# Rotated attention in a stage of its own, with a native float32 product of values and probabilities

## The chip, the cores and the metric

One core of a Trainium2 chip runs the whole kernel. The metric is device time in microseconds (us). The engines are TensorE (PE; its weight loads are listed as PEld), VectorE (DVE), ScalarE (ACT), GpSimd (POOL) and SyncE (SP), which issues most transfers. Each works through its own queue in order; semaphores tie them together.

## What is computed

A chain of eight blocks on x of 8 x 128 tokens of 512 features, each added to x: an attention with a bias, a gated feed-forward block with scaled weights, an attention on latents, a low-rank block, a linear attention, another low-rank block, the rotated attention of this case, and a mixture of experts. The rotated attention is:

```python
q = (query @ wq).reshape(bs, s, 32, 128).transpose(0, 2, 1, 3)
k = (key @ wk).reshape(bs, s, 8, 128).transpose(0, 2, 1, 3)
v = (value @ wv).reshape(bs, s, 8, 128).transpose(0, 2, 1, 3)
q = _rope(q)                        # x * cos + rot * sin, rot = [-x2, x1]
k = _rope(k)
qg = q.reshape(bs, 8, 4, s, 128)
scores = jnp.einsum('bhgqd,bhkd->bhgqk', qg, k) / scale      # scale = sqrt(128)
masked = jnp.where(mask[:, None, None].astype(bool), scores, -1000000000.0)
w = jax.nn.softmax(masked, axis=-1)
out = jnp.einsum('bhgqk,bhkd->bhgqd', w, v)
return out.transpose(...).reshape(bs, s, 4096) @ wo
```

Its query is the layer norm of x, its keys and values come from the context. There are 8 batches of 128 tokens, 32 query heads and 8 heads of keys and values.

## The kernel before

The blocks are grouped into six phases that run one after another (`PHASES`): `first_attention_phase`, `swiglu_phase`, `attention_phase` with the description `L1`, `middle_phase`, `attention_phase` with `L3`, and `experts_phase`. Each phase has its own tiles and semaphores and ends with a barrier. The change touches the fifth. x, the normed and turned x (`G.xn`), the context (`G.ctx`) and the eight banks of PSUM (`G.ps`) are shared.

Most float32 products are made as three passes: a tile is kept as a high half (rounded to fp32r) and a low half (the rest), and `product` (line 60) multiplies high by high (L64), low by high (L67) and high by low (L68). Some products are native float32: scores in `L3` (L535), transposes, and the values times probabilities of `first_attention_phase` (L1369).

`attention_phase` with `L3` works through 8 groups (one head of keys and values and four of queries each), in a hardware loop. In a group the 1024 tokens are two halves, a and b, of four batches. The steps of a group are written out by hand as an order string; every engine walks the same string and does its part of each step. Steps: K, V, Q (projections, 12 passes of 128x512; V gives turned values), U (turns the values back), S (scores of one head for four batches, 4 native products of 128x128), E (exponentials on ACT), N (reciprocal of the sums on DVE, division of the probabilities on GpSimd), T (turns the probabilities of a head), A (values times probabilities of one batch, four heads, 128x512), O (output projection of a batch, 12 passes, added into x by DVE), W0 to W9 (a piece of weights for wo, or of the next group's wq, wk, wv: ACT rounds it to the high half, L636, GpSimd subtracts for the low half, L455). aHK and aHQ in the string are dropped when it is read.

For K and Q, DVE multiplies by cosines and sines (L709, L712) and GpSimd adds (L467). After T, ACT copies and rounds the turned probabilities (L654), DVE makes their low half (L787); U likewise (L623, L742). After S, DVE adds the mask (L764), takes the negated maximum (L770) and scales it (L773); the exponential applies the scale. After A, ACT rounds the heads (L659), DVE makes their low half (L793). Projections use PSUM banks 0 and 1, S banks 2 and 3, T bank 4, A banks 5 and 6, O bank 7.

Ahead of the first group, `Norm` normalises the eight tiles of x (L193 on ACT, L138 on DVE), PE turns them all (L220), and GpSimd prepares the first weights: it rounds the four pieces of wq (L76) and makes the six low halves (L445); ACT rounds wk and wv (L615). PE begins the first K only after all of wq and wk is ready (`pe.wait_ge(w_ready, g * NP + N_QK)`).

Of the kernel before, what the change touches and what calls it, by code (L numbers as in the profile page):

```python
# [19 lines left out]
F32, F32R = mybir.dt.float32, mybir.dt.float32r  # L20
BF16, I32, U32, U8 = mybir.dt.bfloat16, mybir.dt.int32, mybir.dt.uint32, mybir.dt.uint8
ALU, ACT, AX = mybir.AluOpType, mybir.ActivationFunctionType, mybir.AxisListType

P = 128
B = 8
D = 512
C = D // P
TOK = B * P
HALF = TOK // 2
HB = B // 2  # L30
EPS = 1e-5
MASKED = -1e30
# [27 lines left out]
def product(nc, out, wt, x, first, last, begun=None):  # L60


    (wh, wl), (xh, xl) = wt, x
    ins = nc.tensor.matmul(out, wh, xh, start=first, stop=False)  # L64
    if begun is not None:
        ins.then_inc(begun, 1)
    nc.tensor.matmul(out, wl, xh, start=False, stop=False)  # L67
    return nc.tensor.matmul(out, wh, xl, start=False, stop=last)  # L68
# [10 lines left out]
def at(pair, *index):  # L79
    return pair[0][index], pair[1][index]  # L80


ALL = slice(None)


def tile_stats(nc, G, tile):


    return nc.vector.bn_stats(G.stats[:, tile, :], G.x[:, tile, :])
# [871 lines left out]
def experts_phase(nc, G, d, out):  # L961
# [6 lines left out]
    with ExitStack() as ctx:  # L968
# [94 lines left out]
        def _(v):  # L1063
# [47 lines left out]
    bias=False, mask=None, rope=False,  # L1111
    order="aK0 aK1 aQ0 aV0 aS0 aE0 aN0 aQ1 W0 aQ2 aS1 aT0 aE1 aN1 aQ3 aS2 aE2 aU0 aN2 aV1 aT1 aS3 bK0 W1 bK1 "
          "aE3 aT2 aN3 W2 bQ0 bQ1 W3 bS0 aU1 aT3 bE0 bQ2 bN0 aA0 bS1 bE1 aA1 aO0 bS2 aA2 aO1 aA3 bN1 bE2 bT0 "
          "bQ3 bN2 W4 W5 bV0 bS3 bT1 bE3 bU0 bV1 bN3 bT2 aO2 W6 bU1 bT3 aO3 bA0 W7 bA1 bO0 bA2 bO1 W8 W9 bA3 "
          "bO2 bO3")
L3 = Attention(
    "l3", groups=8, dh=128, shared_kv=True, on_latents=False, scale=float(1 / np.sqrt(np.float32(128))),
    bias=False, mask="float", rope=True,
    order="aK0 aHK0 aQ0 W0 aHQ0 aQ1 aHQ1 aQ2 aV0 aHQ2 aS0 aE0 aQ3 aHQ3 aS1 aU0 aN0 aS2 aE1 W1 bV0 aN1 aS3 aT0 "
# [3 lines left out]


FIRST_GROUP = (
# [11 lines left out]
def in_steps(order):  # L1137
    out = []
    for word in order.split():
        half, name = ("ab".index(word[0]), word[1:]) if word[0] in "ab" else (0, word)  # L1140
        out.append((half, name[0], int(name[1:])))
    return out


def first_attention_phase(nc, G, d):
# [443 lines left out]
def middle_phase(nc, G, d):  # L1589
# [304 lines left out]
                    tile_stats(nc, G, n)  # L1894


PHASES = [
    lambda nc, G, d, out: first_attention_phase(nc, G, d),
    lambda nc, G, d, out: swiglu_phase(nc, G, d),
    lambda nc, G, d, out: attention_phase(nc, G, d, L1),  # L1900
    lambda nc, G, d, out: middle_phase(nc, G, d),
    lambda nc, G, d, out: attention_phase(nc, G, d, L3),
    lambda nc, G, d, out: experts_phase(nc, G, d, out),
]

# [1 line left out]
def build_program(nc, d, out):  # L1907
    with ExitStack() as ctx:
# [8 lines left out]
        G.ps = ctx.enter_context(nc.psum_tensor("ps", [P, 8, 512], F32))  # L1917
        for phase in PHASES:
            phase(nc, G, d, out)
# [73 lines left out]
```

## Time and profile before

| | us |
|---|---|
| median of 3 runs | 2537.45 (2536.03 to 2539.08) |
| profiled execution, time | 2537.16 |
| profiled execution, span of the core | 2535.5 |

| engine | busy us | share of span |
|---|---|---|
| PE | 2397.6 | 95% |
| DVE | 1142.2 | 45% |
| ACT | 911.6 | 36% |
| POOL | 873.4 | 34% |

The rotated attention stands in the stretch from about 1672 us to 2328 us of the span. In the views of the trace, times are counted from the start of the span. PE's matmuls are pipelined: the duration of one (0.39 us for 128x512) is longer than the distance to the next, so steps are priced by the distance between starts. A native float32 product of two matrices shows as two records.

### The profile page before, as it was taken

What the parts mean: (1) busy time and instruction counts of PE and PEld (TensorE: products, weight loads), DVE (VectorE), ACT (ScalarE), POOL (GpSimd) and SP (SyncE); (2) the same over time, 40 slices, a digit from 0 to 9 for tenths busy, and PEclk for the clock granted to TensorE, in tenths of its full rate; (3) what the DMA queues carried; (4) which work ended last, traced back from release to release, by engine and by line L of the source; (5) the groups of instructions that cost most, each with busy time, mean ns of one, the idle gap of its engine ahead of it and who ended that gap; (6) DMA issues with size and microseconds to landing.
All of it is one profiled execution on the core that took longest, in us unless ns stands there. A gap on an engine that the chain in (4) does not pass through costs nothing. (4 is left out here: it accounts for less than half of the span.)

```text
span 2535.5 us, 34388 instructions
## 1 busy us (share of the span) xinstructions
PE 2397.6 (95%) x11680; PEld 1923.6 (76%) x11680; DVE 1142.2 (45%) x1942; ACT 911.6 (36%) x2388; POOL 873.4 (34%) x660
## 2 busy tenths in 40 slices
PE   7999999999999979998999998979999999997999
PEld 5888888888888868886777776657777777776787
DVE  6322323232222344435443444566766567666322
ACT  5533344343334321114444543534433344333000
POOL 3323131331313067752322321134544345333441
PEclk9999999999999989998999999989999999999999
DMA  4111020210201032301100001121101111001111
GB/s 145 54 35 57 14 70 12 58 46 25 62 8 54 0 121 94 99 33 38 29 12 22 21 4 44 69 61 38 34 24 33 37 37 33 25 21 30 50 46 41
DMA packets 56961, 110.09 MB, mean 43 GB/s; under 512 B 7632, under 2 KB 12240, under 8 KB 56784
## 3 DMA queue, kind: packets, MB, share of 16 engines
q1 hardware_dynamic: 51440, 93.96, 12.6%
q0 software_dynamic: 3024, 11.01, 1.2%
q10 hardware_dynamic: 2448, 4.52, 0.5%
q8 instruction: 24, 0.39, 0.1%
q14 instruction: 25, 0.20, 0.0%
HBM read 107.37 MB, written 2.10 MB: 43 GB/s over the span
## 5 line engine op out<-in xcount | busy, mean ns | idle before, releaser
L64 PE MATMUL ps<-l_wo_hi,l_heads_hi 128*128 128x512 f32 (+1 forms) x640 | 260.0, 406 | 26.6 <-DVE all_x L800 16.7
L64 PE MATMUL ps<-all_xn_hi,l_wq_hi 128*128 128x512 f32 (+1 forms) x640 | 258.5, 404 | 0.0
L67 PE MATMUL ps<-all_xn_hi,l_wq_lo 128*128 128x512 f32 (+1 forms) x640 | 252.3, 394 | 0.0
L68 PE MATMUL ps<-all_xn_lo,l_wq_hi 128*128 128x512 f32 (+1 forms) x640 | 252.2, 394 | 0.0
L68 PE MATMUL ps<-l_wo_lo,l_heads_hi 128*128 128x512 f32 (+1 forms) x640 | 250.4, 391 | 0.0
L67 PE MATMUL ps<-l_wo_hi,l_heads_lo 128*128 128x512 f32 (+1 forms) x640 | 250.1, 391 | 0.0
L462 POOL TENSOR_TENSOR l_probs<-l_probs,l_recip 128x512 f32<-128x512 f32 (+1 forms) x96 | 127.3, 1326 | 313.4 <-DVE l_recip L778 313.4
L1281 POOL TENSOR_TENSOR l_probs<-l_probs,l_recip 128x512 f32<-128x512 f32 x64 | 66.7, 1042 | 483.2 <-DVE l_recip L1563 483.0
L64 PEld LDWEIGHTS ps<-l_wo_hi,l_heads_hi 128*128 128x128 f32 (+1 forms) x640 | 120.2, 188 | 66.4 <-issue 29.0
L64 PE MATMUL ps<-all_ctx_hi,l_wk_hi 128*128 128x512 f32 (+1 forms) x352 | 145.3, 413 | 8.3 <-POOL l_wk_lo L445 8.3
L1553 DVE TENSOR_TENSOR l_probs<-ps,l_bias 128x512 f32<-128x512 f32 x64 | 44.2, 691 | 219.3 <-PE ps L1353 219.2
L68 PEld LDWEIGHTS ps<-all_xn_lo,l_wq_hi 128*128 128x128 f32 (+1 forms) x640 | 116.6, 182 | 32.1
L68 PEld LDWEIGHTS ps<-l_wo_lo,l_heads_hi 128*128 128x128 f32 (+1 forms) x640 | 120.1, 188 | 26.8
L67 PE MATMUL ps<-all_ctx_hi,l_wk_lo 128*128 128x512 f32 (+1 forms) x352 | 140.4, 399 | 0.0
L68 PE MATMUL ps<-all_ctx_lo,l_wk_hi 128*128 128x512 f32 (+1 forms) x352 | 140.4, 399 | 0.0
L67 PEld LDWEIGHTS ps<-all_xn_hi,l_wq_lo 128*128 128x128 f32 (+1 forms) x640 | 116.9, 183 | 28.2
L64 PEld LDWEIGHTS ps<-all_xn_hi,l_wq_hi 128*128 128x128 f32 (+1 forms) x640 | 116.8, 183 | 28.2
L67 PEld LDWEIGHTS ps<-l_wo_hi,l_heads_lo 128*128 128x128 f32 (+1 forms) x640 | 120.5, 188 | 22.4
L659 ACT CAST l_heads_hi<-ps 128x512 fp32r<-128x512 f32 (+1 forms) x96 | 56.2, 585 | 224.3 <-PE ps L68 223.5
L800 DVE TENSOR_TENSOR all_x<-all_x,ps 128x512 f32<-128x512 f32 x96 | 65.9, 686 | 130.3 <-PE ps L68 130.3
L467 POOL TENSOR_TENSOR l_q<-l_straight,l_crossed 128x512 f32<-128x512 f32 x64 | 82.6, 1291 | 108.9 <-DVE l_crossed L712 108.9
L645 ACT ACTIVATE l_probs<-l_probs,l_neg_max 128x128 f32<-128x128 f32 x256 | 99.8, 392 | 54.4 <-DVE l_neg_max L773 54.1
(270 smaller groups left out, 5789.9 us busy)
## 6 DMA issues: line engine op xcount, KB each, us to landing
l_stage<-in_l_wq SPq DMA_DIRECT2D x64, 256.0 KB, 2.6
l_stage<-in_l_wo SPq DMA_DIRECT2D x64, 256.0 KB, 2.6
glu_scales<-in_glu_scale SPq DMA_DIRECT2D x21, 512.0 KB, 4.1
glu_stage<-in_glu_w POOLq DMA_DIRECT2D x21, 512.0 KB, 5.0
l_stage<-in_l_wv SPq DMA_DIRECT2D x40, 256.0 KB, 2.6
l_stage<-in_l_wk SPq DMA_DIRECT2D x40, 256.0 KB, 2.6
moe_stage<-in_experts SPq DMA_DIRECT2D x32, 256.0 KB, 2.6
l_stage<-in_l_wq SPq DMA_DIRECT2D x16, 192.0 KB, 2.4
```

Source lines behind the costliest of these rows:

```text
L64: ins = nc.tensor.matmul(out, wh, xh, start=first, stop=False)
L67: nc.tensor.matmul(out, wl, xh, start=False, stop=False)
L68: return nc.tensor.matmul(out, wh, xl, start=False, stop=last)
L462: nc.gpsimd.tensor_tensor(pj, pj, recip[:, n, :].unsqueeze(2).to_broadcast([P, HB, NK]), ALU.mult).then_inc(probs_ready, 1)
L467: nc.gpsimd.tensor_tensor(rotated_to(kind, n), straight[:, m % 2, :], crossed[:, m % 2, :], ALU.add).then_inc(rotated_out, 1)
L645: last = nc.scalar.activation(dst, src, ACT.Exp, bias=neg_max[:, n, b:b + 1], scale=A.scale, accum_out=sums[:, n, b:b + 1])
L659: nc.scalar.copy(heads[0][:, m % HEAD_RING, :], G.ps[0:dh, HEAD + m % HEAD_BANKS, :]).then_inc(heads_hi, 1)
L800: nc.vector.tensor_tensor(x, x, G.ps[:, OUT, :], ALU.add).then_inc(added, 1)
L1281: nc.gpsimd.tensor_tensor(pj, pj, recip[:, n, :].unsqueeze(2).to_broadcast([P, HB, P]), ALU.mult).then_inc(probs_ready, 1)
L1553: step(nc.vector.tensor_tensor(pj, sc, bias[:, n, :].unsqueeze(1).to_broadcast([P, HB, P]), ALU.add))
```

## The change

The description `L3` and its order string go; `last_attention_phase` takes the place of `attention_phase(nc, G, d, L3)`. It has its own code, built like `first_attention_phase`:

- The values and the turned probabilities stay float32 in one tile each; A is one native product of 128x512. ACT only copies after T and U, and DVE does nothing there.
- The scale is multiplied into cosines and sines for Q, once (`q_cos`, `q_sin`); the maximum isn't scaled any more, nor the exponential.
- T and A take turns in banks 4 and 5 (`turn_bank`), O in banks 6 and 7, and O's wait on `added` has a credit of two.
- The first group has an order of its own. Its norm is in the order: M (moments and root), X0 to X3 of each half (ACT norms a tile, PE turns it, ACT rounds, DVE makes the low half), Y0 to Y5 (first weights, wk and wv first, rounded on ACT, low half on GpSimd), G (mask). K, V and U of both halves stand ahead of the first Q. All eight tiles are normed on ACT.
- The other groups have a new order string. Waits on PE name the last reader of a bank (`bank_read`, `bank_turned`); `K` waits only for wk, `V` for wv, `Q` for all.
- Code: first group, a loop over six groups, last group, on ACT, DVE and GpSimd; first group and a loop over seven on PE.

```diff
-L3 = Attention(
-    "l3", groups=8, dh=128, shared_kv=True, on_latents=False, scale=float(1 / np.sqrt(np.float32(128))),
-    bias=False, mask="float", rope=True,
-    order="aK0 aHK0 aQ0 W0 aHQ0 aQ1 aHQ1 aQ2 aV0 aHQ2 aS0 aE0 aQ3 aHQ3 aS1 aU0 aN0 aS2 aE1 W1 bV0 aN1 aS3 aT0 "
-          "aE2 aN2 bK0 aE3 aN3 aT1 bHK0 bQ0 W2 aT2 bHQ0 bQ1 aT3 bHQ1 bQ2 aA0 W3 bHQ2 bQ3 bS0 aA1 bS1 bE0 aO0 "
-          "bHQ3 bN0 aA2 bS2 W4 bE1 aO1 bN1 aA3 bT0 W5 bS3 bE2 bN2 bT1 bE3 bN3 aO2 bT2 W6 bU0 W7 bT3 aO3 bA0 "
-          "bA1 W8 bO0 bA2 bO1 bA3 bO2 bO3 W9")
+LAST_FIRST_GROUP = (
+    "aM0 Y0 aX0 Y1 Y2 aX1 aK0 Y3 Y4 aX2 aX3 aV0 bX0 aU0 Y5 bV0 aG0 bK0 aQ0 aQ1 bX1 aS0 aQ2 bX2 aS1 bU0 bX3 aQ3 aE0 "
+    "aN0 aE1 aE2 W0 aS2 aN1 bQ0 aN2 aS3 bQ1 aT0 bQ2 W1 bS0 aN3 aT1 aE3 aT2 bQ3 aT3 W2 bS1 aA0 W3 bS2 aA1 bE0 bE1 "
+    "bS3 bN0 aA2 aO0 aO1 bE2 aA3 bE3 bN1 bN2 bN3 bT0 aO2 W4 bT1 bT2 bT3 aO3 bA0 bA1 bO0 bA2 W5 W6 bA3 bO1 W7 bO2 W8 "
+    "bO3 W9 ")
+LAST_GROUPS = (
+    "aQ0 aK0 aQ1 aQ2 aS0 aV0 W0 aS1 aU0 aE0 aQ3 aE1 aN0 aN1 aS2 W1 bV0 aS3 aE2 W2 aE3 aN2 aT0 aN3 bQ0 aT1 bK0 W3 "
+    "aT2 aT3 bQ1 aA0 aA1 bU0 bS0 bQ2 bS1 bE0 aO0 bE1 bS2 bN0 W4 bN1 bQ3 aA2 aO1 bE2 bS3 bN2 aA3 bE3 bN3 bT0 aO2 bT1 "
+    "W5 bT2 W6 bT3 aO3 bA0 W7 bA1 W8 bO0 W9 bA2 bA3 bO1 bO2 bO3 ")
...
+    PROJ, SCORE, TURN, OUT = 0, 2, 4, 6
+    P_RING, H_RING = 4, 2
...
+        @block.sync
+            for n in range(NY):
+                load(0, NJ + n, n)
+                if n == 0:
+                    sp.dma_start(cos[:], d["cos"]).then_inc(table_in, 16)
+                    sp.dma_start(sin[:], d["sin"]).then_inc(table_in, 16)
+                if n == NY - 2:
+                    sp.dma_start(mask_raw.rearrange("p (b k) -> p b k", b=B), d["l3_mask"].rearrange("b q k -> q b k")
+                                 ).then_inc(mask_in, 16)
...
+        @block.tensor
+                    if kind in TURNED:
+                        if kind in ("K", "V"):
+                            pe.wait_ge(w_ready, g * NW + ("K", "V").index(kind) + 1)
+                        if kind == "Q" and n == 0 and half == 0:
+                            pe.wait_ge(w_ready, g * NW + NY)
+                        if at_start and kind == "Q" and n == 0:
+                            pe.wait_ge(xn_out, HB * (half + 1))
+                        job(g, steps, half, kind, n)
...
+                    elif kind == "A":
+                        bank_turned(g, steps, (half, kind, n))
+                        pe.wait_ge(turned_out, g * HEADS + NJ * (half + 1))
+                        pe.wait_ge(v_ready, g * 2 + half + 1)
+                        nc.tensor.matmul(G.ps[:, turn_bank(steps, (half, kind, n)), :], v[:, half, n * dh:(n + 1) * dh],
+                                         probsT[:, :, n * P:(n + 1) * P], start=True, stop=True).then_inc(headed, 1)
...
+        @block.scalar
+                        if kind == "V":
+                            nc.scalar.copy(valuesT[:], bank).then_inc(values_out, 1)
+                        else:
+                            nc.scalar.copy(v[:, half, :], bank).then_inc(v_ready, 1)
...
+                    elif kind == "T":
+                        a.wait_ge(turned, g * HEADS + i + 1 + P_RING)
+                        nc.scalar.copy(probsT[:, n, :], G.ps[:, turn_bank(steps, (half, kind, n)), :]).then_inc(turned_out, 1)
...
+        @block.vector
+                if steps is FIRST and m == 0:
+                    dve.wait_ge(table_in, 32)
+                    nc.vector.tensor_scalar(q_cos[:], cos[:], SCALE, None, ALU.mult).then_inc(scaled, 1)
+                    nc.vector.tensor_scalar(q_sin[:], sin[:], SCALE, None, ALU.mult).then_inc(scaled, 1)
...
-    lambda nc, G, d, out: attention_phase(nc, G, d, L3),
+    lambda nc, G, d, out: last_attention_phase(nc, G, d),
```

## Rows read from the trace of the kernel before

**Rows 1.** The page, busy time: us (share of the span) and instructions.

```profile
PE 2397.6 (95%) x11680; PEld 1923.6 (76%) x11680; DVE 1142.2 (45%) x1942; ACT 911.6 (36%) x2388; POOL 873.4 (34%) x660
```

**Rows 2.** Stretches: us, then busy by engine PE, PEld, DVE, ACT, POOL, clock, DMA.

```profile
1769.75:1849.51 79.76, 75.17 (x369) 60.46 (x368) 51.77 (x88) 30.68 (x95) 33.93 (x28) 1.00 0.12 33
1849.51:1929.28 79.77, 75.17 (x369) 60.45 (x368) 51.77 (x88) 30.68 (x95) 33.94 (x28) 1.00 0.11 33
1688.31:1769.75 81.44, 76.82 (x369) 61.76 (x369) 51.09 (x87) 30.06 (x94) 35.21 (x29) 0.98 0.15 42
...
352.40:461.46 109.06, 107.43 (x545) 89.65 (x544) 31.30 (x56) 43.42 (x120) 29.11 (x24) 1.00 0.14 41
1669.50:1688.31 18.81, 6.85 (x34) 6.10 (x33) 11.68 (x29) 10.25 (x17) 11.10 (x9) 0.73 0.50 151
```

**Rows 3.** Timeline of PE, second group: start us, us, then the instruction.

```profile
1809.81 0.39 PE L64 MATMUL ps<-all_xn_hi,l_wq_hi 128*128 128x512 f32 x1
1810.04 0.40 PE L67 MATMUL ps<-all_xn_hi,l_wq_lo 128*128 128x512 f32 x1
...
1811.21 1.05 PE L535 MATMUL ps<-l_k,l_q 128*128 128x128 f32 x8
1812.02 0.48 PE L64 MATMUL ps<-l_probsT_hi,l_v_hi 128*128 128x512 f32 x1
1812.34 0.39 PE L67 MATMUL ps<-l_probsT_hi,l_v_lo 128*128 128x512 f32 x1
```

**Rows 4.** Timeline of PE, near the end of that group.

```profile
1829.50 0.66 PE L551 MATMUL ps<-all_ident,l_probs 128*128 128x128 f32 x4 [0.96 <-DVE l_probsT_lo L787]
1829.91 0.48 PE L64 MATMUL ps<-l_wo_hi,l_heads_hi 128*128 128x512 f32 x1
...
1832.52 0.39 PE L68 MATMUL ps<-l_wo_lo,l_heads_hi 128*128 128x512 f32 x1
1832.75 0.39 PE L64 MATMUL ps<-l_probsT_hi,l_v_hi 128*128 128x512 f32 x1
...
1833.43 0.39 PE L64 MATMUL ps<-l_probsT_hi,l_v_hi 128*128 128x512 f32 x1
...
1834.99 0.50 PE L64 MATMUL ps<-l_wo_hi,l_heads_hi 128*128 128x512 f32 x1 [0.72 <-DVE l_heads_lo L793]
```

**Rows 5.** Waits of PE, 1769.75 to 2248.35: total us, times, longest.

```profile
PE ps L551 <- DVE l_probsT_lo L787: 11.7, 18, 1.0
PE ps L64 <- DVE all_x L800: 10.0, 24, 0.9
PE ps L64 <- DVE l_heads_lo L793: 4.3, 6, 0.7
```

**Rows 6.** Timeline of PE in the middle phase, native products.

```profile
1600.33 3.60 PE L1735 MATMUL ps<-mid_w,mid_xT 128*128 128x512 f32 x8
1603.76 0.60 PE L1712 MATMUL ps<-all_ident,mid_h 128*128 128x128 f32 x4
```

**Rows 7.** Groups by line and form of DVE, 1769.75 to 1849.51: busy us, mean ns.

```profile
L787 DVE TENSOR_TENSOR l_probsT_lo<-ps,l_probsT_hi 128x512 fp32r<-128x512 f32 x8 | 5.5, 685 | 1.0 <-ACT l_probsT_hi L654 0.7
...
L773 DVE TENSOR_SCALAR l_neg_max<-l_neg_max 128x4 f32<-128x4 f32 x8 | 2.4, 304 | 0.3
```

**Rows 8.** Timelines of PE, of GpSimd and of ACT, start of the phase.

```profile
1676.12 6.33 PE L220 MATMUL ps<-all_ident,l_probs 128*128 128x128 f32 x32 [6.10 <-ACT l_probs L193]
1688.31 0.79 PE L64 MATMUL ps<-all_ctx_hi,l_wk_hi 128*128 128x512 f32 x1 [5.86 <-POOL l_wk_lo L445]
1688.90 0.63 PE L67 MATMUL ps<-all_ctx_hi,l_wk_lo 128*128 128x512 f32 x1
1689.32 0.63 PE L68 MATMUL ps<-all_ctx_lo,l_wk_hi 128*128 128x512 f32 x1
...
1675.99 1.04 POOL L76 TENSOR_TENSOR l_wq_hi<-l_stage,all_zero 128x512 fp32r<-128x512 f32 x1 [64.64 <-DMA l_stage<-in_l_wq]
...
1675.25 1.52 ACT L193 ACTIVATE l_probs<-all_x,l_ln_shift,l_ln_rstd 128x512 f32<-128x512 f32 x2 [0.47 <-DVE l_ln_shift L172]
```

331 lines of the change are left out of this document (added).

## The prediction

> **What bounds the kernel now.** I read the page's list of busy time first: TensorE (PE) is busy for 95% of the span, no other engine for half of it [rows 1]. Then the stretches of the rotated attention: its groups repeat with one period, 79.76 us, at the full clock, PE busy for 75.17 of it [rows 2]. So a group costs what PE's queue costs, plus the holes in it. Last the timeline of PE inside one group, which prices each kind of step by the distance between starts, and the holes.
>
> - A projection step (Q, K, V) is 12 passes, 0.233 us apart: 2.80 us [rows 3]. An output step (O) is 12 passes 0.23 apart: 2.76 [rows 4].
> - S (scores): 0.81 [rows 3]. T (turning the probabilities), and U like it: 0.41, from 1829.50 to 1829.91. A (values times probabilities), three passes: 0.68, from 1832.75 to 1833.43 [rows 4].
>
> One group has 12 projections, 8 O, 8 S, 8 T, 2 U, 8 A: 33.6 + 22.1 + 6.5 + 4.1 + 5.4 = 71.7 us bare. The period is 79.76, so 8.1 us are holes and the short delays when a product follows a short step. The waits view of six groups says whose they are: T waits for the low half of the turned probabilities that VectorE (DVE) makes, with one bank to turn into (11.7 us in 18 waits); O waits for DVE's addition into x, with one output bank (10.0); O waits for the low half of the heads (4.3) [rows 5]. The largest hole in the timeline, 0.96 us ahead of the T at 1829.50, is of the first sort [rows 4].
>
> **The change, part by part.**
>
> *A: one native product for three passes.* Removed: 8 x 0.68 us a group. Added: 8 native float32 products of 128x512. The trace has this very form in the stage before: L1735 issues 4 such products as 8 records, at 1600.33, and the transposes behind them start at 1603.76; (1603.76 - 1600.33)/4 = 0.86 us each [rows 6]. So one native product is dearer than three passes, by 0.18 us: 1.4 us a group, 11.5 us over 64. I take 0.86 whole; the bounds are 0.86 (products that follow one another) and 0.96 (with an entry of 0.1, as the first A pass after an S at 1812.02 has, 0.32 to the next where 0.23 is usual [rows 3]). The Trainium skill, "TensorE: Matmul & The Clock Gate", section "Back-to-back issue gap", has a matmul of 512 columns at the full clock at about 216 ns. Applied to the native product as one instruction, this would make the change a gain of about 0.47 us each, 30 us in all; the trace disagrees, since each product is two records that take 0.43 us.
>
> *DVE's work that goes.* The low half of the turned probabilities (8 x 0.69 us a group) and the scaling of the negated maximum (2.4 us a group) [rows 7], with the low half of the values. None of it is on PE's queue; its worth is the holes. T no longer waits for DVE, only for ScalarE's (ACT) copy, and it gets a second bank, though shared: T had bank 4 alone and A banks 5 and 6, now both take turns in 4 and 5; O has banks 6 and 7 in place of 7 alone. The scale is put into a second pair of tables for Q, made once: two instructions of 128x128, hidden ahead of the first Q rotation.
>
> *What the holes become.* No row shows the new order, but the first attention stage is staged in the same way: shared T/A banks, two output banks, native A, probabilities undivided. Its period is 109.06 us [rows 2] for 24 projections, 8 O, 16 S and A of 0.81, 8 T: 67.2 + 22.1 + 13.0 + 3.3 = 105.6 bare; 3.5 over bare. Along the new order, with DVE's rotation 2.1 us, GpSimd's addition 1.3, ACT's copies 0.6, I find small waits in five places: the fourth S on its rotated Q (0.2), the first T on its division (0.3), the third S of the second half (0.2), the last T on ACT's copy (0.5), the first O after the pair bA0 bA1, where A to O takes 2.24 us now [rows 4] and about 2.4 after, against 1.7 of cover (0.7). That is 1.9, and about 1.2 of entries: 3.1. I take 3.3, between the two. Bounds: 1.2 (entries alone) and 8.1 (as now).
> New period: 71.7 + 1.4 + 3.3 = 76.4 to 76.5; I take 76.5. Against 79.76 that is -3.26, over the 7 groups behind the first: -22.8 us.
>
> *The first group and the norm ahead of it.* Now PE turns the eight normed tiles from 1676.12 (6.33 us), then is idle for 5.86 until the low half of the keys' weights, because GpSimd does four roundings and six low halves in one chain from 1675.99, and it starts the keys at the lower clock: 0.42 us between passes at 1688.90 and 1689.32, where 0.23 is the rate at full clock [rows 8]. From 1676.12 to the first pass of the second group (1769.75) it is 93.6 us. After: ACT does all roundings and all normed tiles, and K and V, which need only the context, stand between the transposes. The sum: 71.7 + 1.4 + 3.3, eight turned tiles at 0.41 (3.3), low clock at the start, and waits at the start. The low clock: granted 0.73 on average in the stretch 1669.50 to 1688.31 [rows 2], which covers the transposes at 0.2 us each and the idle time behind them; in the new order PE starts equally cold, and two tiles and about seven passes of K fall in that time: 2 x 0.4 + 7 x 0.2 = 2.2. The waits: ACT needs 0.76 us per normed tile [rows 8], 0.6 per copy, 0.6 per rounding, so the second tile, K0 (GpSimd's low half, 1.3), U0 (ACT's copy) and the first S (rotation) wait; I take 2.5, with bounds 0 and 5.9 (today's idle time). Sum 84.4, so -9.2; with the bounds -12 to -6. Each queue: Sync loads wk and wv ahead of wq, tables behind the first, mask behind the fifth; these are off PE's path since the mask is needed only at the first S. GpSimd loses four roundings, DVE four normed tiles, ACT gains both (4 x 0.6 + 4 x 0.8 = 5.6 us), spread over some 17 us in which it has about 14 us of work. In the steady groups ACT and GpSimd do what they did.
>
> The Trainium skill, the same page, section "Part 1: The HAM clock gate", says that the array is throttled by default and activity releases it. The trace agrees: 0.42 us a pass after the idle 5.86 us, 0.23 later. By it, waits at the start that keep PE idle would be paid twice, as the last rival below has it from rows.
>
> *The end.* The last group keeps its additions and statistics; nothing is late there that is not now.
>
> **Sum.** -22.8 - 9.2 = -32.0 us. The profiled execution took 2537.16 us, its span 2535.5; the median of the three runs is 2537.45. Forecast: span 2503.5, time 2505.5.
>
> **The rivals.**
> 1. *The holes stay in part.* The single banks go, but the new shared T/A ring makes its own. For it: ACT's copy of T stands in its queue behind exponentials of 1.6 us for a head. Against: the first stage runs with the same ring at 3.5. If half of the difference stays, the period is 78.9: -6 - 6.8 (the first group less by the same 2.4) = -13, 2524.5. Chance 0.13.
> 2. *Slower: heads come late to the shared ring.* Each A frees its bank only when DVE has made the heads' low half, in a queue with rotations and scores. If each of the 8 A steps then held PE for one DVE instruction (0.69), a group would be 76.5 + 5.5 = 82.0: 7 x 2.2 - 9.2 + 5.5 = +12, 2549. It decides from a mean wait of 0.5 us per A: (32/64). For it: the dearer product leaves PE with 11.5 us to win back first, and O waits for heads now [rows 5]. Against: two steps always stand between an A and the next user of its bank, except in the tail. Chance 0.06.
> 3. *Nearly no holes.* Entries alone, 1.2 over bare: period 74.3, -38 - 11 = -49, 2488. Chance 0.06.
> 4. *A native product at the price of one pass* (0.23 against 0.68), from the skill's gap in the sentence above: in rows, 64 x (0.86 - 0.23) = 40 less than my forecast, 2465. The two records of 0.43 [rows 6] speak against it. Chance 0.01.
> 5. *The start brings nothing.* ACT's longer chain keeps PE idle as long as now, and the lower clock lasts until V is through: the first group gains only 3.3 as the others: 2511. It lies in the range. Chance 0.10, with the forecast's own 0.64.
>
> That the change does not do what it says is no rival with a time: only the records of A would differ.
>
> **Chances and range.** The forecast and rival 5 (2495 to 2518) hold 0.74. The range 2492 to 2521 adds half of rival 1 and the edge of rival 3; its ends are periods of 74.9 and 78.3 with the first group at -12 and -6. A measurement of this kernel tells about 0.2% (5 us) from no change: 2532.4 to 2542.5. Faster 0.92, same 0.03, slower 0.05.
>
> **What would show it.** In the new profile: A as two records some 0.43 us apart, 0.86 in sum; a group period near 76.5 in the stretches; no wait of T for DVE, hardly any of O for x; DVE's busy time lower by about 8 us a group; the first K pass near 1678 rather than 1688. I am wrong if the period is over 78.3 or under 74.9, or if PE idles over 6 us in all between the first transpose and the first Q.

## The result and the profile after

| | us |
|---|---|
| before, median of 4 runs | 2537.24 (2536.03 to 2539.08) |
| after, median of 4 runs | 2504.9 (2503.84 to 2505.28) |
| ratio | 0.9871, 95% interval 0.9854 to 0.9888 |
| profiled execution after: time, span | 2505.07, 2503.4 |

The forecast was 2505.5 us, the span 2503.5. The stretches of the changed kernel answer to [rows 2]; the first begins with the first transpose of the phase, the others with the first pass of a group. The columns are those of [rows 2].

```profile
1676.23:1761.67 85.44, 81.53 (x393) 63.71 (x393) 48.38 (x81) 42.87 (x116) 41.50 (x34) 0.98 0.21 63
1761.67:1838.17 76.50, 75.36 (x360) 59.17 (x361) 42.86 (x70) 28.97 (x94) 33.75 (x28) 1.00 0.14 41
1838.17:1914.54 76.37, 75.21 (x361) 59.04 (x360) 43.04 (x70) 28.97 (x94) 33.79 (x28) 1.00 0.12 34
```

The group's period fell from 79.76 to 76.4 us, though PE is as busy as before in it (75.2 for 75.17): the dearer product took the place of holes. DVE lost 8.9 us a group. Over seven periods that is 7 x 3.36 = 23.5 us. From the first transpose to the second group it is 85.4 for 93.6, or 8.2 us. Together 31.7 of the 32.1 by which the span fell. Of the 8.2 us, 3.4 are the shorter group itself; the start itself gives 4.8.

The waits of PE for other engines in six groups, 1761.67 to 2220.13, answer to [rows 5] (total us, times, longest):

```profile
PE ps L64 <- DVE l_heads_lo L2302: 3.3, 6, 0.5
PE ps L2124 <- POOL l_q L2039: 1.6, 6, 0.3
PE ps L2132 <- ACT l_probsT L2209: 1.4, 6, 0.2
PE ps L64 <- POOL l_wq_lo L2025: 0.2, 1, 0.2
```

The two longest entries of before are gone: T (11.7) and O for x (10.0). What is left sums to 6.5 us for 26.0.

The timeline of PE near the end of a group answers to [rows 4]:

```profile
1818.44 1.04 PE L2132 MATMUL ps<-all_ident,l_probs 128*128 128x128 f32 x8
1819.71 0.66 PE L2132 MATMUL ps<-all_ident,l_probs 128*128 128x128 f32 x4 [0.24 <-ACT l_probsT L2209]
...
1822.98 1.88 PE L2139 MATMUL ps<-l_probsT,l_v 128*128 128x512 f32 x4
1825.40 0.50 PE L64 MATMUL ps<-l_wo_hi,l_heads_hi 128*128 128x512 f32 x1 [0.54 <-DVE l_heads_lo L2302]
```

Two native products are four records. Where other steps follow at once they can be priced: two stand from 1795.86 to the U at 1797.58, 0.86 us each. Both holes that the order leaves at the end of a group are in view: the last T waits for ACT's copy, the first O for the low half of the heads.

```profile
1795.86 1.88 PE L2139 MATMUL ps<-l_probsT,l_v 128*128 128x512 f32 x4
1797.58 0.60 PE L2088 MATMUL ps<-all_ident,l_valuesT 128*128 128x128 f32 x4
```

The timeline of PE at the start of the phase answers to [rows 8]:

```profile
1676.23 1.11 PE L2116 MATMUL ps<-all_ident,l_probs 128*128 128x128 f32 x4 [5.92 <-ACT l_probs L2165]
1677.65 1.11 PE L2116 MATMUL ps<-all_ident,l_probs 128*128 128x128 f32 x4 [0.30 <-ACT l_probs L2165]
1678.41 0.77 PE L64 MATMUL ps<-all_ctx_hi,l_wk_hi 128*128 128x512 f32 x1
1678.99 0.63 PE L67 MATMUL ps<-all_ctx_hi,l_wk_lo 128*128 128x512 f32 x1
...
1680.27 0.42 PE L67 MATMUL ps<-all_ctx_hi,l_wk_lo 128*128 128x512 f32 x1
1680.53 0.40 PE L68 MATMUL ps<-all_ctx_lo,l_wk_hi 128*128 128x512 f32 x1
```

The first K pass starts at 1678.41 instead of 1688.31, and passes are 0.23 us apart from 1680.5 on. All four projections of K and V from the context are over before the first Q at 1693.28, where in the kernel before only one was, at 1692.77.

### The profile page after: what moved, and what is told of

Same layout as the page of the kernel before. It is cut to its first block and busy times, and to the rows that moved or that the text cites. A ratio compares the mean times of both kernels' runs of the same rounds, so it can differ in the third digit from the quotient of the medians.

```text
span 2503.4 us, 33680 instructions
## 1 busy us (share of the span) xinstructions
PE 2396.9 (96%) x11616; PEld 1910.7 (76%) x11616; DVE 1072.1 (43%) x1796; ACT 905.7 (36%) x2390; POOL 867.5 (35%) x656
## 5 line engine op out<-in xcount | busy, mean ns | idle before, releaser
L462 POOL TENSOR_TENSOR l_probs<-l_probs,l_recip 128x1024 f32<-128x1024 f32 x32 | 60.6, 1895 | 231.7 <-DVE l_recip L778 231.7
L64 PE MATMUL ps<-l_wv_hi,all_ctx_hi 128*128 128x512 f32 x256 | 106.6, 416 | 10.2 <-POOL l_wv_lo L1255 9.9
L67 PE MATMUL ps<-l_wv_hi,all_ctx_lo 128*128 128x512 f32 x256 | 102.6, 401 | 0.0
```

Source lines behind the costliest of these rows:

```text
L462: nc.gpsimd.tensor_tensor(pj, pj, recip[:, n, :].unsqueeze(2).to_broadcast([P, HB, NK]), ALU.mult).then_inc(probs_ready, 1)
```

## The experiments

Theory 1 is that of the prediction: PE's queue bounds the phase; the native product is dearer, and the gain comes from holes (T's, O's) and from the start. The main rival is that the native product itself, or the load it takes off DVE, brings the gain. All edits but one are made to the changed kernel. A period is the distance between the first passes of two groups.

### One part alone, in the kernel before

```diff
 # attention_phase, for L3: v and probsT are one float32 tile each
-                                last = product(nc, bank, at(v, ALL, s, slice(n * dh, (n + 1) * dh)),
-                                               at(probsT, ALL, s, ALL, cols), s == 0, s == NS - 1)
+                            last = nc.tensor.matmul(bank, v[:, 0, n * dh:(n + 1) * dh], probsT[:, :, cols],
+                                                    start=True, stop=True)
 # ACT copies after T and U; VectorE's low halves (L742, L787) go
```

> The kernel before, with one part of the change alone: values and probabilities stay float32 in one tile, A is one native product, and VectorE makes no low halves after T and U; order, banks, start and scaling as before. Theory 1: PE pays 64 x 0.18 = 11.5 us more, and the holes of T (2.6 us a group, three of them) close, 21 us in all: about 10 us less than before, 2524 to 2532 us. Rival (with the old order the time of VectorE only moves to other waits, so the dearer product stands alone): 2549 us. Rival of the change's words (the native product brings the whole gain): 2505 us.

Measured: 2527.74 us (2525.82 to 2528.71) beside 2537.81, ratio 0.9958 (0.9946 to 0.9971). Its period and waits of PE (1770 to 2240, six groups):

```profile
1771.32:1849.85 78.53, 75.90 (x361) 59.08 (x360) 44.86 (x78) 30.37 (x95) 33.87 (x28) 1.00 0.12 33
```

```profile
PE ps L551 <- POOL l_probs L462: 5.7, 6, 1.0
PE ps L64 <- DVE all_x L805: 5.2, 6, 0.9
PE ps L64 <- DVE l_heads_lo L798: 3.3, 6, 0.5
```

The period is 78.5 for 79.8: the waits of T for DVE are gone, one for the division (1.0 us) has come in their place, and O's waits for x are half of what they were, at one place a group in place of four. So this part is worth 10 us, as theory 1 had it, by way of the holes and in spite of the product's price. It is not the whole gain: both rivals (2549 and 2505 us) fall.

### Three passes again, in the new order

```diff
-        nc.tensor.matmul(G.ps[:, turn_bank(...), :], v[:, half, n * dh:(n + 1) * dh],
-                         probsT[:, :, n * P:(n + 1) * P], start=True, stop=True).then_inc(headed, 1)
+        product(nc, G.ps[:, turn_bank(...), :], at(v, ALL, half, slice(n * dh, (n + 1) * dh)),
+                at(probsT, ALL, ALL, slice(n * P, (n + 1) * P)), True, True).then_inc(headed, 1)
 # v and probsT are pairs; VectorE makes their low halves at the steps U and T
```

> The changed kernel with A as before: probabilities and values split into high and low halves, low halves on VectorE, three passes in place of the one native product; all the rest (banks, order, start) as changed. Theory 1 (PE's queue bounds the stage, the native product is dearer by 0.18 us, and the holes went because T got a second bank and the order is new): 64 x 0.18 = 11.5 us less on PE, VectorE's 10 low halves a group cost at most 6 us in holes: 2493 to 2500 us. Rival (the holes of T went because VectorE no longer makes low halves): the holes of T return, 2.6 us a group, +21 us, so 2514 us or more.

The second run leaves the low halves away and gives the rounded tiles to all three passes (the product is then three times too large and lacks the low parts):

> As the run with three passes, but no low halves are made: the product takes the rounded halves three times, so the part of the values and probabilities below fp32r is left out of the result. It separates the product's price on PE from VectorE's work. Theory 1: 64 x 0.18 us less than the changed kernel, 2493 us. Rival (a native product runs beside something that hides its length): no change, 2505 us. The difference to the run with low halves is what VectorE's low halves cost.

Measured: 2508.71 us (2506.0 to 2509.97) with low halves, 2496.38 us (2495.15 to 2498.17) without. The stretch of one group, with and then without:

```profile
1839.34:1916.22 76.88, 74.49 (x369) 60.43 (x368) 49.27 (x80) 29.16 (x94) 33.89 (x28) 1.00 0.11 34
```

```profile
1760.04:1835.50 75.46, 73.94 (x368) 60.62 (x369) 42.88 (x70) 29.00 (x94) 33.82 (x28) 1.00 0.14 42
```

The waits of PE with low halves (1770 to 2220):

```profile
PE ps L2133 <- DVE l_probsT_lo L2307: 6.4, 18, 0.6
PE ps L64 <- DVE l_heads_lo L2311: 4.3, 6, 0.7
PE ps L2125 <- POOL l_q L2040: 2.8, 6, 0.5
```

Three passes are cheaper on the path, by 1.0 us a group (76.4 to 75.4) and 8.5 in all; I had 1.4 and 11.5. The missing 0.4 us a group stands in the waits of the run without low halves, 1760.04 to 2212.56: they are longer than those of the changed kernel (4.3 for 3.3 and 2.8 for 1.6 in six groups, together 0.4 a group), so the dearer product covers a part of them.

```profile
PE ps L64 <- DVE l_heads_lo L2302: 4.3, 6, 0.7
PE ps L2124 <- POOL l_q L2039: 2.8, 6, 0.5
```

The low halves cost 12.3 us (2508.71 - 2496.38), where I had set 6 as the most and the rival 21: at 2508.71 the run with low halves lies between the two forecasts (up to 2500, and from 2514), and neither held. T waits for DVE again at three places a group, with 6.4 us idle where it was 11.7 under the old order. So in the new order the native product nets 3.8 us: 12.3 for the low halves that it saves, less 8.5 for its price. The intervals of the two ratios to the kernel before (0.9882, to 0.9899 at most, and 0.9871) overlap, but the periods tell them apart, 76.9 and 76.4 in every group.

### The native product twice

```diff
+                        for turn in range(2):
                             last = nc.tensor.matmul(G.ps[:, turn_bank(...), :], v[...], probsT[...], start=True, stop=True)
```

> The changed kernel with every native product A issued twice into the same bank (the second starts the bank anew, so the result is the same). It measures the price of one on the path. Theory 1 (PE's queue is the bound): 64 x 0.86 = 55 us more, less what fills the holes behind A (0.5 us a group in the tail): 2554 to 2562 us. Rival (part of A's time lies beside waits that would be there anyway): under +45 us.

Measured: 2549.5 us (2548.84 to 2551.67), 44.6 more than the changed kernel; the profile of one group:

```profile
1848.74:1930.62 81.88, 81.55 (x378) 62.20 (x376) 43.36 (x70) 28.96 (x94) 33.78 (x28) 1.00 0.11 32
```

It adds 5.5 us a group for 6.9 us of products: 0.70 of each 0.86 us is on the path. The rest fills holes, above all that between the pair bA0 bA1 and the first O: PE is now busy for 81.55 of 81.88, and from the pair to the O it is 3.27 us for 2.42, with two products of 0.86 more and no idle time left.

```profile
1830.97 3.59 PE L2140 MATMUL ps<-l_probsT,l_v 128*128 128x512 f32 x8
1834.24 0.55 PE L64 MATMUL ps<-l_wo_hi,l_heads_hi 128*128 128x512 f32 x1
```

The forecast of theory 1, 2554 to 2562, missed. The measured 44.6 us lies at the rival's bound of 45, too near to it to tell on which side. PE's queue decides, and part of A's length is covered.

### One output bank

```diff
-                            last = product(nc, G.ps[:, OUT + m % 2, :],
+                            last = product(nc, G.ps[:, OUT, :],
-            dve.sem_inc(added, 2)
+            dve.sem_inc(added, 1)
```

(and the addition on DVE likewise.)

> The changed kernel, but O uses one bank (6) and may run only one addition ahead, as before the change. Theory 1: O's waits for the addition into x return: 10.0 us in six groups of the old trace, with the entries of some 0.1 us each about 2 us a group, and 3 in the tail where three O follow one another: +12 to +20 us, 2517 to 2525 us. Rival (those waits were only a symptom of late VectorE work): under +4 us.

Measured: 2541.96 us (2539.97 to 2544.09), ratio 1.0017 (1.0007 to 1.0026): 37 us more than the changed kernel, and slower than the kernel before. The forecast of theory 1, 2517 to 2525, missed by far, and so did the rival. PE's longest wait in the groups from 1767 to 2256 (total us, times, longest), where the changed kernel has none for x:

```profile
PE ps L64 <- DVE all_x L2307: 18.1, 12, 2.1
```

The timeline of PE at the end of a group:

```profile
1918.89 0.39 PE L64 MATMUL ps<-l_wo_hi,l_heads_hi 128*128 128x512 f32 x1
...
1921.88 0.47 PE L64 MATMUL ps<-l_wo_hi,l_heads_hi 128*128 128x512 f32 x1 [2.14 <-DVE all_x L2307]
...
1923.67 0.63 PE L64 MATMUL ps<-l_wo_hi,l_heads_hi 128*128 128x512 f32 x1
...
1924.95 0.63 PE L64 MATMUL ps<-l_wo_hi,l_heads_hi 128*128 128x512 f32 x1
...
1927.31 0.48 PE L64 MATMUL ps<-l_wo_hi,l_heads_hi 128*128 128x512 f32 x1 [0.87 <-DVE all_x L2307]
```

The timeline of DVE there:

```profile
1920.44 0.69 DVE L2302 TENSOR_TENSOR l_heads_lo<-ps,l_heads_hi 128x512 fp32r<-128x512 f32 x1 [2.99 <-ACT l_heads_hi L2213]
1921.05 0.68 DVE L2307 TENSOR_TENSOR all_x<-all_x,ps 128x512 f32<-128x512 f32 x1
```

And stretches with the granted clock: two short ones there, a whole group, and the one group of four in which the clock did not fall:

```profile
1918.00:1922.00 4.00, 1.86 (x9) 1.25 (x8) 1.29 (x2) 0.59 (x1) 0.00 (x0) 1.00 0.12 41
1923.00:1926.00 3.00, 3.00 (x9) 2.13 (x7) 0.00 (x0) 0.00 (x0) 0.00 (x0) 0.50 0.00 0
...
1848.56:1930.13 81.57, 77.38 (x361) 59.84 (x360) 43.06 (x70) 29.01 (x94) 33.80 (x28) 0.98 0.11 32
...
2011.36:2091.33 79.97, 75.79 (x361) 58.90 (x360) 43.07 (x70) 29.01 (x94) 33.80 (x28) 1.00 0.11 33
```

The order string ends with bA3 bO1 bO2 bO3. DVE has the low half of bA3 in its queue ahead of the addition of bO1; ACT may round bA3 only when bO1 has read its slot of the heads' ring. So O1's addition comes late by a whole round, and with one bank O2 waits for it: 2.14 us idle. After this PE gets the lower clock (0.50; 1924.95 - 1923.67 = 1.28 for three passes, 0.43 each). What this costs is seen between two groups: 81.57 us with the lower clock at the end, 79.97 without, 1.6 us. The group of 79.97 has the same hole ahead of O2, and no lower clock behind it; so a hole of 2.14 us was followed by the lower clock in most groups and not in every one:

```profile
2084.67 0.47 PE L64 MATMUL ps<-l_wo_hi,l_heads_hi 128*128 128x512 f32 x1 [2.14 <-DVE all_x L2307]
```

The other 3.6 us over the changed kernel's 76.4 are the holes, 2.14 ahead of O2 and 0.87 ahead of O3, and their entries. I had carried over the sizes of the waits in the old order (1.7 us a group), but what one bank costs is set by the order around it. The Trainium skill, "TensorE: Matmul & The Clock Gate", section "HAM oscillation — how this bites in real kernels", has a matmul loop whose idle stretches, waits for transfers of some 3 to 5 us, bring the lower clock back in every turn, so that it is paid again and again. This trace agrees in part: it has the lower clock behind a shorter hole, 2.14 us, at the end of three of four groups (81.57, 81.23 and 81.61 us long) and not of the fourth (79.97).

### The norm first

```diff
-    "aM0 Y0 aX0 Y1 Y2 aX1 aK0 Y3 Y4 aX2 aX3 aV0 bX0 aU0 Y5 bV0 aG0 bK0 aQ0 aQ1 bX1 aS0 aQ2 bX2 aS1 bU0 bX3 aQ3 aE0 "
+    "aM0 aX0 aX1 aX2 aX3 bX0 bX1 bX2 bX3 Y0 Y1 Y2 Y3 Y4 Y5 aK0 aV0 aU0 bV0 aG0 bK0 aQ0 aQ1 aS0 aQ2 aS1 bU0 aQ3 aE0 "
```

> The changed kernel, but in the first group all eight tiles are normed and turned before any first weight is rounded and any K or V is projected. Theory 1 (the start gains by K and V between the transposes): ScalarE needs 8 x 1.3 us for tiles, then the keys' halves: first K pass near 1688 us, as before the change, so PE idles 3 us and starts at the lower clock, and it costs 4 to 9 us: 2509 to 2514 us. Rival (the start gained only because GpSimd no longer rounds): under 1 us.

Measured: 2515.71 us (2515.06 to 2516.05), 10.8 more. The first pass of K:

```profile
1688.20 0.80 PE L64 MATMUL ps<-all_ctx_hi,l_wk_hi 128*128 128x512 f32 x1 [2.54 <-POOL l_wk_lo L2025]
```

and the granted clock (third column from the end) in two stretches of this kernel, then in two of the changed kernel:

```profile
1676.00:1688.00 12.00, 8.11 (x32) 5.48 (x30) 5.53 (x8) 10.61 (x19) 1.13 (x1) 0.50 0.38 126
1688.20:1694.50 6.30, 6.30 (x15) 5.00 (x16) 0.77 (x3) 1.30 (x3) 5.46 (x5) 0.51 0.47 151
```

```profile
1676.00:1680.30 4.30, 3.77 (x13) 2.98 (x14) 0.69 (x1) 3.52 (x7) 2.15 (x2) 0.50 0.85 275
1680.30:1693.00 12.70, 12.13 (x60) 9.69 (x59) 5.61 (x10) 8.39 (x15) 6.93 (x6) 1.00 0.55 161
```

The K pass stands at 1688.20 as expected, and the loss is above the 9 us that I gave it at most. The lower clock lasts to about 1694.5, through 14 passes, where the changed kernel has it until 1680.3, through two tiles and some four passes. All the later groups have the period 76.4. This start is not that of the kernel before, though the first K pass stands at the same time. From the first transpose to the second group it takes 96.4 us, 20.0 more than a period, where the kernel before has 13.9 (93.6 - 79.8). The difference lies behind the first K pass, in the longer stretch at the lower clock and in waits of 0.77 us for ACT, 0.74 and 1.55 for GpSimd and 0.86 for DVE. The rival, that GpSimd's roundings were the gain (under 1 us here), falls: they are gone here too.

### The scale on VectorE

```diff
-    nc.vector.tensor_reduce(neg_max[:, n, :], pj, AX.X, ALU.max, negate=True).then_inc(max_ready, 1)
+    step(nc.vector.tensor_reduce(neg_max[:, n, :], pj, AX.X, ALU.max, negate=True))
+    nc.vector.tensor_scalar(neg_max[:, n, :], neg_max[:, n, :], SCALE, None, ALU.mult).then_inc(max_ready, 1)
```

(The exponential gets `scale=SCALE`, and Q is rotated with `cos` and `sin`.)

> The changed kernel with the scale back where it was: VectorE scales the negated maximum (2.4 us a group in the old trace) and the exponential applies it. Theory 1 (VectorE has slack, its worth is only the holes): each chain from scores to exponentials grows by 0.2 us and only the fourth T waits for it: 0 to +4 us. Rival (VectorE's load is what the period follows): +2.4 us a group, +19 us, 2524 us.

Measured: 2506.16 us (2505.35 to 2507.92), 1.3 more than the changed kernel, less than the times can tell; the period is 76.6 for 76.4, and DVE has 2.3 us more a group:

```profile
1836.04:1912.63 76.59, 75.22 (x361) 59.05 (x360) 45.12 (x78) 28.95 (x94) 33.84 (x28) 1.00 0.12 34
```

The 0.2 us a group is seen in the waits, where an S waits for its rotated Q 2.8 us in six groups (1762 to 2221) instead of 1.6:

```profile
PE ps L2124 <- POOL l_q L2039: 2.8, 6, 0.5
```

So DVE's load in itself decides little (2.3 us more of it cost 0.2); it counts only where PE waits for a result.

### Two orders for the last holes

```diff
-    "... aA2 aO1 bE2 bS3 bN2 aA3 bE3 bN3 bT0 aO2 bT1 "
+    "... aA2 aO1 bE2 bS3 bN2 aA3 bT0 bE3 bN3 aO2 bT1 "      # third copy first
+    "... aA2 aO1 bE2 aA3 bS3 bN2 bT0 bE3 bN3 aO2 bT1 "      # values before scores
```

> The changed kernel again, as a reference for the two that follow on the same chip: 2503 to 2506 us.

> The changed kernel with one word moved in the order of the groups behind the first: the first T of the second half stands ahead of the last exponential and division, so ScalarE copies it out before that exponential. Theory 1 (the last T waits because ScalarE's copies queue behind the exponential: 0.24 us idle and about as much in entries): 0.2 to 0.5 us a group, 1 to 4 us less. Rival (ScalarE's later exponential makes the last division late instead): no change.

> As the run before, and also the last A of the first half stands ahead of the last scores S of the second half, where PE now waits 0.25 us for the rotated Q. Theory 1: that wait is filled too, 2 to 6 us less than the changed kernel in all, unless the chain from those scores to the last T (mask, maximum, exponential, division) becomes late by up to 0.7 us a group, which would give the gain back. Rival: the chain is late and it is 2 to 5 us slower.

Measured: 2505.07 us (2504.61 to 2506.2) for the changed kernel, 2505.92 (2503.03 to 2506.53) and 2506.73 (2505.74 to 2508.47) for the two orders; periods 76.4, 76.4 and 76.6. Neither beats it. The first brought none of the 1 to 4 us of theory 1: the last T waits exactly as before,

```profile
1819.96 0.66 PE L2132 MATMUL ps<-all_ident,l_probs 128*128 128x128 f32 x4 [0.24 <-ACT l_probsT L2209]
```

so the wait has nothing to do with the exponential. The timeline of ACT in the changed kernel agrees: the copy of the second T of the half starts as soon as PE has made it, after 0.78 us in which ACT was idle.

```profile
1819.07 0.59 ACT L2209 COPY l_probsT<-ps 128x512 f32<-128x512 f32 x1 [0.78 <-PE ps L2132]
```

With two banks for three T in a row, the third waits for this copy of 0.6 us. The rival had no change too, but for another reason. In the second, the wait for the rotated Q is gone and a longer one has come:

```profile
1820.41 0.63 PE L2132 MATMUL ps<-all_ident,l_probs 128*128 128x128 f32 x4 [0.99 <-POOL l_probs L2044]
```

The chain from the last scores to the T became critical by 0.99 us: a little more than was filled. This is the mechanism of the rival, at 1.7 us where it had 2 to 5.

## Why the prediction was right, and where it was off

- *The bound.* Right: PE is the bound. Doubling A adds 44.6 us; 2.3 us more of DVE work a group adds 0.2 us a group.
- *A, 0.86 for 0.68 us.* The durations held (two in 1.72 us). The step "1.4 us a group, 11.5 us" was too large: on the path it is 1.0 and 8.5 us, because a longer A fills part of the waits behind it; the forecast held since it counted holes and products together.
- *The holes, 3.3 us over bare.* Right as a sum: 76.4 less 73.1 is 3.3, and the first attention stage, from which it was taken, has 3.5. The walk had 3.1 from two terms that were both off. It had waits of 1.9 us in five places; PE waits 1.1 us a group (6.5 in six), in three: the last T 0.24 us (0.5 predicted), the first O 0.54 idle (0.7), an S for its rotated Q 0.25 (0.2). The first T on its division and the other S do not wait. What is left over bare, 2.2 us, would be entries (the delays when a product follows a short step), where I had 1.2. That the two errors cancel is luck; the stage that was already built in this way is what the value can rest on.
- *The source of the holes' gain.* The sum did not split it. Now: native values and probabilities 1.2 us a group in the old order (10 us), order, banks and the scale 2.1 us a group.
- *The first group, -9.2.* Measured -8.2. Of my 84.4 the two terms for the start were 4.7; measured they are 85.4 less 79.7 (73.1 bare, 3.3 of holes, 3.3 for the tiles) = 5.7. The lower clock cost less (until 1680.3, some 1.7 us for 2.2, an estimate from the distances in the timeline), and what is left for waits is more (4.0 for 2.5). The waits that I named (the second tile, K0, U0, the first S) were small: PE idles 0.87 us between the first transpose and the first Q. The largest wait was not in the sum, 1.55 us of a T for the division of its probabilities:

```profile
1725.87 0.63 PE L2132 MATMUL ps<-all_ident,l_probs 128*128 128x128 f32 x4 [1.55 <-POOL l_probs L2044]
```

The first group gained 1.0 us less than forecast and the periods 0.7 more, so the total of 32 is closer than its parts.
- *Rival 1 and rival 2 (holes in the shared ring).* They did not come: PE waits once a group for heads, 0.54 us. Rival 3 was out of reach for this order: with all 1.1 us of waits filled, a period is 75.3, not 74.3. Rival 4 fell with the distance between native products, 0.86 us.
- *The forecast of the last rival, a start that brings nothing.* A start with the norm first costs 10.8 us, where rival 5 had 5.9 (9.2 less 3.3); its 2511 would have been 2515.7.

What stays open: how the 2.1 us a group divide between the new order and the second banks, since no run has the new banks in the old order, and only O's bank was taken back alone; and whether three passes with low halves off DVE's queue (on GpSimd, say) would keep some of the 8.5 us; it was not tried.

## What to carry to other kernels

Price a stage by the distances between starts on the bounding engine, and its holes by a stage that is already built in the new way. A dearer product can still pay, when it frees an engine on whose results the bounding one waits: the price is counted on PE's queue, the gain in the waits. Before a bank is given up or won, look at which additions stand behind others in an in-order queue: the missing bank cost about 10 us of waits in six groups of the old order, and 37 us in the new one. That the new order depends on this bank does not make the bank the cause of the whole gain.

## What was unexpected of the hardware

A hole of 2.14 us in a loop that is otherwise full was followed by a granted clock of 0.50 in the stretch 1923 to 1926, in the run with one output bank; in most groups, not in all, and at 1.6 us each. And in the run with the norm first the clock stayed at 0.50 from 1676 on, through eight tiles of transposes with short waits between them and one of 2.54 us behind (PE busy for 8.11 of 12.00 us) and then through 14 passes without a hole, until about 1694.5. In the changed kernel 3.77 us busy of 4.30, with the first passes of K behind two tiles, were followed by 1.00 at once.
